# Writing out the turns of the two max phases for TensorE and VectorE

### What is the reference?

```python
# layer 0
h = relu(edge_attr @ W1.T + b1)
msg = (h @ W2.T + b2) * x[src]
agg = segment_sum(msg, dst)
x = layernorm(x + relu(x @ Ws.T + bs + agg @ Wn.T + bn))
# layer 1: twice, with other weights
m = relu(h @ Wp + bp)
agg = segment_max(m[src], dst)          # empty segments give 0
h = l2norm(h @ Ws + agg @ Wn + b)       # relu before the norm the first time
# end
x = layernorm(x + h)
```

### What was edited?

For TensorE and VectorE, and in the two max phases alone, the 14 turns are emitted one after the other as straight code, with constants in place of the register. ScalarE, GpSimd and SyncE keep `turns`, and so do all engines in phase 0.

```diff
+    def straight(body, tail, n):
+
+        for J in range(BT):
+            for k in range(n):
+                body(J, k)
+        tail()
+
     def turns(eng, body, tail, n=K):
...
# tensor_program
-                turns(pe, body_max, tail, UNITS)
+                straight(body_max, tail, UNITS)
...
# vector_program
-                turns(dve, body_max, tail, UNITS)
+                straight(body_max, tail, UNITS)
```

### Where does the old version spend its time?

How to read it: one execution, slowest core, us unless ns; L and a number is a source line. 1 busy time by engine, 2 the same in 40 slices (tenths; PEclk the granted TensorE clock), 3 DMA queues, 4 the chain that set the end, 5 groups by cost and what they waited for, 6 DMA issues and landing times.

```text
span 5274.9 us, 85019 instructions
## 1 busy us (share of the span) xinstructions
PE 4487.3 (85%) x24436; PEld 3423.3 (65%) x24436; DVE 3598.6 (68%) x8328; ACT 608.3 (12%) x1592; POOL 3493.5 (66%) x3477
## 2 busy tenths in 40 slices
PE   6888888888888888499888998889798888888886
PEld 6777777777777777366556665566565666556654
DVE  6667666666666666377666777667577777777776
ACT  1111112111111111000000000000100000000000
POOL 7777777777777777277656666564277766566650
PEclk9955556555556555699989998999799999999998
DMA  5887888788888888776656666666576666666663
GB/s 158 225 254 219 265 221 252 229 260 231 244 241 245 246 238 244 253 206 188 189 156 169 181 176 176 169 167 198 165 197 178 176 184 181 177 169 186 179 178 89
DMA packets 725545, 1062.46 MB, mean 201 GB/s; under 512 B 322417, under 2 KB 620082, under 8 KB 710434
## 3 DMA queue, kind: packets, MB, share of 16 engines
q1 hardware_dynamic: 614338, 889.31, 52.1%
q0 software_dynamic: 110944, 170.63, 17.5%
HBM read 818.08 MB, written 241.51 MB: 201 GB/s over the span
## 4 chain that ended last, share of the span: by engine, by line
PE 43%; DVE 6%; issue 6%; DMA 1%; POOL 1%; ACT 1%; DVEq 0%; SPq 0%; ACTq 0%; POOLq 0%
PE b_ps L1539 30%; PE b_ps L1556 6%; PE b_ps L1601 2%; PE b_ps L1420 1%; PE b_ps L1405 1%; DVE b_ring L2172 1%; POOL b_ring L1365 1%; PE b_ps L1546 1%; DVE b_acc L2162 1%; DVE b_node_new L2049 1%; DMA b_a_sb<-b_a_tab 0%; PE b_ps L1610 0%; PE b_ps L1398 0%; DVE b_x_run L2205 0%; DVE b_t L2092 0%
## 5 line engine op out<-in xcount | busy, mean ns | idle before, releaser
L1539 PE MATMUL b_ps<-b_a_sb,b_m_sb 128*96 128x512 bf16 x8232 | 1982.3, 397 | 234.3 <-DVE b_acc L2157 170.7
L1365 POOL DMA_INDIRECT b_ring<-b_m_tab,b_src_idx x1568 | 1533.1, 978 | 691.9 <-issue 552.7
L1345 POOL DMA_INDIRECT b_ring<-x_rows,b_src_idx x1563 | 1641.0, 1050 | 478.4 <-issue 475.8
L1539 PEld LDWEIGHTS b_ps<-b_a_sb,b_m_sb 128*96 128x96 bf16 x8232 | 1041.3, 129 | 992.1 <-DVE b_acc L2157 177.2
L2162 DVE TENSOR_TENSOR b_acc<-b_ps,b_acc 96x512 f32<-96x512 f32 x1316 | 901.0, 685 | 460.4 <-PE b_ps L1539 424.1
L1445 PE MATMUL b_ps<-b_w2a_sb,b_hT 97*128 97x96 f32 x3126 | 728.2, 405 | 307.4 <-DVE b_ring L2019 209.4
L1445 PEld LDWEIGHTS b_ps<-b_w2a_sb,b_hT 97*128 97x128 f32 x3126 | 658.0, 308 | 479.0 <-DVE b_ring L2019 225.4
L1456 PE MATMUL b_ps<-b_ring,b_hot 128*128 128x96 f32 x3126 | 697.5, 394 | 0.3 <-DVE b_ring L2019 0.3
L1456 PEld LDWEIGHTS b_ps<-b_ring,b_hot 128*128 128x128 f32 x3126 | 658.4, 307 | 0.4 <-DVE b_ring L2019 0.4
L1375 POOL DMA_INDIRECT b_x_ring<-b_m_tab,b_x_idx x336 | 318.0, 947 | 493.7 <-issue 335.0
L2172 DVE SCALAR_TENSOR_TENSOR b_ring<-b_ring,b_keep_b 128x96 f32<-128x96 f32 x1456 | 460.3, 316 | 66.9 <-DVE b_held L2188 18.1
(11 more groups left out here) (177 smaller groups left out, 3510.3 us busy)
## 6 DMA issues: line engine op xcount, KB each, us to landing
b_a_sb<-b_a_tab SPq DMA_DIRECT2D x532, 640.0 KB
b_low_bc<-b_low_tab SPq DMA_DIRECT2D x56, 3136.0 KB
b_a_tab<-b_a_new SPq DMA_DIRECT2D x56, 3136.0 KB
b_ea_sb<-b_ea SPq DMA_DIRECT2D x112, 256.0 KB
b_ring<-b_m_tab,b_src_idx POOLq DMA_INDIRECT x1568
b_ring<-x_rows,b_src_idx POOLq DMA_INDIRECT x1563
b_x_rows_in<-b_xrel_tab SPq DMA_DIRECT2D x28, 577.5 KB, 4.9
b_agg<-b_agg_tab SPq DMA_DIRECT2D x42, 336.0 KB
```

Source lines behind the costliest of these rows:

```text
L1345: pool.indirect_dma_start(ring[:, s, t, :], None, x_rows, bass.IndirectOffsetOnAxis(src_idx[:, s, t:t + 1], 0)).then_inc(gathered0[s][t // ...
L1365: pool.indirect_dma_start(ring[:, u, t, :], None, m_tab[ph - 1], bass.IndirectOffsetOnAxis(src_idx[:, u, t:t + 1], 0)).then_inc(gathered1[ ...
L1539: mm = nc.tensor.matmul(ps_cell[cell_bank(cell)][0:D, :].rearrange("p (s n) -> p s n", s=ND), m3_sb[:, j, part3, :], a_sb[:, c % ABUF, :, ...
```

### How fast was the old version?

| what | before |
|---|---|
| time, median of 3 runs | 5263.48 us (5257.49 to 5284.85) |
| the profiled execution: its own time / its span | 5276.75 us / 5274.9 us |
| TensorE busy | 4487.3 us (85%), 24436 matmuls |
| VectorE busy | 3598.6 us (68%), 8328 instructions |
| GpSimd busy | 3493.5 us (66%) |
| granted clock of TensorE, mean | 0.792 |
| granted clock, 2360 to 5060 us, by stretches of 300 us | 0.89 to 0.95 |
| dense matmuls L1539 | 8232 x, 1982.3 us busy, 234.3 us idle before them, of it 170.7 us ended by VectorE's copy L2157 |
| gathering-batch matmuls L1556 | 3136 x, 367.5 us busy, 1.3 us idle before |
| cells on VectorE L2162 | 1316 x, 685 ns each, 460.4 us idle before, of it 424.1 us ended by L1539 |
| instruction queues | 218 packets, 1.79 MB and 45 packets, 0.74 MB |

### What happened to the run time?

Change in run time: -2.6%.

The changed kernel takes 5135.56 us (median, 5125.94 to 5136.71), the kernel before 5266.41 us over the runs made beside it (5257.49 to 5284.85): a ratio of 0.9743, 95% interval 0.9714 to 0.9772. About 131 us went, 2.6%. The profiled executions have spans of 5134.9 and 5274.9 us, 140 us apart.

The account below looks back on a forecast made before the run. The prediction took TensorE's matmuls to bound the max phases inside a turn, with VectorE's jump back costing at turn edges. Gains of 93 us in phase 1 and 84 us in phase 2, together 177 us, gave 5090 us, range 5045 to 5150 us.

Parts of the forecast that it names:

- the idle time ahead of a turn's first two instructions on VectorE comes from the jump: Edge between two turns: VectorE waits 3.05 us ahead of L2246 and 4.07 us ahead of L2247 because the loop jumps back.
- Phase 1, 11 x 8.49 = 93 us: Gain in phase 1 over 11 jumps: 5.82 us of TensorE idle time plus an estimated 2.67 us each, 93 us.
- the 2.67 us: Restart to next group of 28 in phase 2: 25.62 us behind a jump, 22.95 behind none; also assumed for phase 1.
- Phase 2, 11 x (4.93 + 2.67) = 84 us: Gain in phase 2 over 11 jumps: turns starting 4.93 us closer plus 2.67 us from faster TensorE recovery, 84 us.
- 4.93 us a jump: Phase 2 turn starts: 105.96 us apart between looped turns, 101.03 us from the last looped to the written-out one.
- the two terms: The gains forecast for the max phases from removing jumps: 93 us in phase 1 and 84 us in phase 2.
- The other engines' jumps fall into waiting time they have anyway: ScalarE, GpSimd and SyncE keep their loops; their jumps were said to fall into existing waiting time; no separate size given.
- Constants instead of registers bring little: Shorter waits for constants in place of registers were said to gain little, as matmuls already run back to back.
- Slower by the fetching of straight code: Straight code of 24 more turns stalls on fetching for two engines, adding 293 us: 5380 us; called unlikely, slower outcome 0.04.

### Why was the prediction right in its direction and cause, and too high in one term?

**The main cause.** VectorE's loop did not stay in the engine's instruction memory, so each jump back to its head waited for code: 131.6 us in 22 jumps. TensorE, which can run only three cells ahead, passed this on: its wait for the copy of cell 0 fell from 170.7 to 46.6 us. Between the first and the last copy of each phase 142.3 us went, 113.5 us of it idle time of TensorE and 28.8 us busy time, as the same matmuls ran at a higher granted clock. Written out, VectorE's code comes in ahead of its use: its two waits at the head of a turn are gone. With VectorE alone written out the kernel took 5139.33 us, with TensorE alone 5284.64 us, against 5278.92 us.

**That the idle time ahead of a turn's first two instructions on VectorE comes from the jump: right.** Both waits went with the loop, and fell to 52.7 us in a kernel whose loops hold two turns in a pass and so jump 10 times instead of 22. More exactly it is the fetch behind the jump. With the kernel before and only its VectorE loop of phase 1 moved by 8 instructions there was no fetch and no wait in phase 1, and the kernel took 5185.29 us; moved by 24 it fetched and waited again and took 5243.39 us. The Trainium skill has the rule, in "Runtime: NRT & Kernel Launch", section "Instruction fetch mechanics": prefetch is purely sequential, and a taken branch to a target outside the current window makes the engine wait for a fetch. The traces agree: 40 instruction packets in 900 us of phase 1 before, none with the head moved by 8, and 16 with VectorE alone written out, where its two waits at the start of a turn are gone.

**Phase 1, 11 x 8.49 = 93 us: right, measured 88.2 us.** It was built from 5.82 us of TensorE's idle time and 2.67 us of slow matmuls a jump. Measured in phase 1, TensorE's idle time fell by 60.3 us, 5.5 a jump, and its busy time by 27.9 us, 2.5 a jump, with the granted clock at 0.95 against 0.92. The wait for the copy of cell 0 alone fell by more, from 73.4 to 1.9 us, but other short waits took 11.2 us of that back. That the 2.67 us fit here is luck: they were borrowed from a reading in phase 2 that did not hold there.

**Phase 2, 11 x (4.93 + 2.67) = 84 us: too high, measured 54.1 us.** The first part, 4.93 us a jump, is exact: 11 x 4.93 = 54.2 us, and TensorE's wait for the copy fell from 97.2 to 44.7 us there. The second failed. The step was: behind no jump "TensorE comes back to its fast rate sooner", worth 2.67 us a turn, read from one turn, the last, where the stretch from TensorE's restart to its next group of 28 matmuls took 22.95 us instead of 25.62. After the change the same stretch takes 25.25 to 26.07 us in the last three turns, 26.06 us in that very last one, and TensorE's busy time in the whole phase fell by 0.9 us, not by the 29 us that 11 x 2.67 needs. It could have been seen: even without a jump TensorE waited 4.11 us for the copy of cell 0 at the start of that last turn, since the node work of phase 2 holds VectorE up there, and 3.74 us in a turn after the change, so its clock falls either way. The granted clock just behind that wait was 0.54 (no jump) and 0.50 (jump) of 2.4 GHz before the change, and 0.56 in a turn after it: mostly the lower of the two levels. What the stretch takes in all hangs on a second place, some 20 us on, where the last turn before the change ran at the full clock, as did one turn shown here behind a jump, and the others shown did not.

The windows of TensorE in the kernel before: the restart of the last turn and the 18 dense matmuls ahead of its group of 28, then the restart of a turn behind a jump and the slow part of its 18:

```profile
5130.10:5133.60 3.50, 3.50 (x9) 0.54 1.13 256
5149.00:5152.80 3.80, 3.80 (x19) 1.00 0.36 67
5029.10:5033.20 4.10, 4.10 (x10) 0.50 0.01 3
5049.30:5051.60 2.30, 2.30 (x7) 0.50 0.18 32
```

and after the change the slow part of the 18 in four turns, the last one among them:

```profile
4704.50:4707.00 2.50, 2.50 (x8) 0.59 0.26 55
4804.30:4808.00 3.70, 3.70 (x10) 0.50 0.31 53
4905.90:4908.00 2.10, 2.10 (x6) 0.52 0.21 34
5005.70:5009.00 3.30, 3.30 (x9) 0.50 0.39 74
```

The whole groups of 18 ahead of the group of 28 (start, us), before the change in two turns behind a jump and in the last turn, which had none:

```profile
4521.94 3.88 PE b_ps L1539 x18
5049.30 5.20 PE b_ps L1539 x18
5148.98 3.88 PE b_ps L1539 x18
```

and after it in the last three turns:

```profile
4804.18 6.29 PE b_ps L1546 x18
4905.73 5.03 PE b_ps L1546 x18
5005.54 6.31 PE b_ps L1546 x18
```

Of the 2.67 us, 1.15 were at the restart (6.92 us for 18 matmuls behind a jump, 5.77 behind none) and 1.32 at the second place (5.20 and 3.88 us). The first part did come back after the change: the restart takes 5.77 or 6.65 us. The second did not, and what was won at the restart was lost there, with groups of up to 6.31 us. It had nothing to do with the jump: a turn behind a jump had the quick 3.88 us before the change, and four turns without a jump have the clock at 0.50 to 0.59 there. Between the two places TensorE waits for VectorE's row sums several times; why the clock falls again in one turn and not in another stays open. In phase 1, where the wait at the restart really ended, the busy time did fall.

Between the turns the two terms miss by 5 and 30 us, 35 in all: 177 us forecast, 142.3 us by the starts of the copies. Behind the last copy another 4 us were given back, 3.1 of them in the stretch that had been the quick one. With 2 us ahead of the first turn and between the phases that makes the 140 us between the two spans.

**TensorE's own jump costs nothing: not said, and true by a margin.** The prediction took away the jumps of both engines and counted the edge once, so the sum did not need it. With TensorE's loop kept and only VectorE written out, no dense matmul waited for nothing. With two turns in a pass on both engines TensorE began to wait at its jump, 32.4 us in all, and its queue moved 47 instruction packets in 900 us of phase 1, where the kernel before moved none. From one copy of cell 0 to the next in phase 1 the trace of the kernel before has 1157 instructions of TensorE (532 matmuls, as many weight loads and 93 of its sequencer): a pass of one turn is about 1160 instructions, of two about 2300. By the section "Instruction fetch mechanics" of "Runtime: NRT & Kernel Launch" in the Trainium skill, TensorE's instruction memory holds 2048 instructions and that of most others 512; the traces agree for TensorE in that the first size ran without a wait and the second did not. VectorE's loop of 372 instructions did not stay in two of three placements, though 372 is less than 512, and there the measurement decides.

**The other engines' jumps fall into waiting time they have anyway: right.** ScalarE, GpSimd and SyncE kept their loops, and the gain is there.

**Constants instead of registers bring little: right.** With TensorE alone written out the kernel took 5284.64 us against 5278.92 us. With VectorE's loop of phase 1 moved by 8 instructions, register counts kept and no fetch, the 13 turns of phase 1 took 1310.8 us, no longer than the 1322.3 us with constants.

**Slower by the fetching of straight code: did not come.** After the change 1.0 us of VectorE's time in the max phases goes in short waits for nothing in the program, where the jumps had cost 131.6 us (one of 9.1 us is in both). It fetches less than the loop did: the loop brought in 5 packets a turn and the straight code about 2.

### What carries over to other kernels?

Look in the waits for an engine that waits for "issue" as often as its loop jumps, ahead of the first instructions of the body, and ask whether another engine stands behind it: here 131.6 us of it on an engine busy for 68% made 2.5% of the kernel. Writing the loop out cures it, and is needed only for the engine that waits. A loop that stays in the instruction memory needs no cure, so first see in the DMA queues whether instruction packets move while it runs. A gain that hangs on the clock of TensorE is to be read from many turns, not from one: here one turn promised 2.67 us and eleven gave 0.9 us together.

### What did the runs show of the hardware that was not expected?

- Eight memsets ahead of a loop made the kernel 94 us faster (5278.92 to 5185.29 us), and sixteen more took 58 us of that back. From one copy of cell 0 to the next the trace has 372 instructions on VectorE in a looped turn of phase 1, those of its sequencer included, and 399 in one of phase 2. A fetch on q14 brings 8.2 KB (1.79 MB in 218 packets), which is 128 instructions by the 64 bytes that the Trainium skill gives an instruction in "Vector Engine (DVE) Microarchitecture Reference", section 1.2. Three such blocks hold 384. All the runs fit a memory in which a loop stays if it lies in three blocks: phase 1 with its head near the start of a block does (no packets), 16 places further it does not, and 399 instructions never can. That the head is near a block's start there is inferred: in the kernel before, the second wait came behind the third instruction of the loop, so a block would end there, and 8 places further the head would be the sixth of the next. Two blocks of 256 instructions would not explain the three placements: wherever the loop starts, if its 372 instructions lie in two of them when moved by 8, they also do unmoved or when moved by 24. No loop of another length was tried, so three is what these runs fit, not a limit that was measured.
- The two queues differ in size of fetch. Q14 brings 8.2 KB and q8 brings 16.4 KB a packet (0.74 MB in 45). With VectorE written out and TensorE in its loop no q8 packet moved in phase 1, and 37 did with both written out, so q8 is TensorE's. "Runtime: NRT & Kernel Launch" of the Trainium skill, section "Instruction fetch mechanics", has blocks of 16 KiB for the refill; q8 agrees, VectorE's q14 does not, and there the measurement decides.
- With its loop resident, phase 1 took 1310.8 us for 13 turns, less than the 1322.3 us of the written-out code:

```profile
L2158 DVE COPY b_acc<-b_ps x14: 677/678/687, 2225.4 to 3536.2; 96x512 f32<-96x512 f32 x14
```

The difference lies in TensorE's busy time for the same matmuls: 1219.1 us at a granted clock of 0.97 with the loop resident, 1236.3 us at 0.95 written out. The 20 us that the kernel with two turns in a pass won beyond its forecast lie there too. Why the clock is granted more in these two kernels stays open; nothing was run on it.
